# A two-layer kernel with exact float32 products: bank order of TensorE's weight products from step 4 on, and the order of the last tiles' parts on ScalarE and GpSimd

## Chip, core and metric

One core of one Trainium2 chip runs the whole program. The time is the device time of one execution in microseconds (us). Three executions of the kernel before took 328.77, 329.11 and 329.73 us; the median is 329.11 us.

## What is computed

Eight sequences of 256 tokens with 1024 features pass through two residual layers. The first layer quantises its 1024x1024 weight to a codebook of 8 levels after adding a rank-64 term. The second adds a dense 1024x1024 product and a rank-16 adapter that is picked per sequence.

```
lora_delta = lora_B @ lora_A * (32.0 / 64)
cb = codebook / clip(max(abs(codebook)), 1e-08)
wg = (weight + lora_delta).reshape(O, I // 128, 128)
normalized = wg / exp(scale_log)
idx = searchsorted((cb[:-1] + cb[1:]) * 0.5, normalized, side='left')
w = (cb[idx] - normalized) + normalized
x = x + x @ ((w * scale).reshape(O, I) + lora_delta).T
x = x + (x @ W + (x @ A[adapter]) @ Bm[adapter])
```

## The kernel before

**Two phases.** The kernel folds both layers into one matrix. In the first phase it forms the first layer's effective weight tile by tile, adds the identity to it, and multiplies it with the second layer's weight (`w`, also with the identity added) and with the adapters (`a1`). In the second phase it multiplies the eight sequences with the folded matrix, by a Strassen-like scheme of seven products on 512x512 blocks (`b11`, `b21`, `b22`, and `t1` to `t4`, which are sums and differences of blocks).

**Parts.** Each float32 operand is split into a high and a low part in TensorE's own 32-bit format. A product then takes three matmuls: high by high, high by low and low by high. ScalarE copies the high part, and GpSimd or VectorE subtracts it from the original for the low part.

**The 16 steps of the first phase.** `STEPS` is 16, `NJ` is 4, `LAST` is 15. Step k works on one tile of 128x512 values. `q = k // NJ` says which quarter of the output it belongs to and `j = k % NJ` which quarter of the sum. For each tile:

- TensorE makes the low-rank term (`delta_product`, L1259, 4 matmuls, five steps ahead), and ScalarE copies it out (`copy_delta`, L627).
- GpSimd adds and scales (`weigh` L507, `normalise` L514).
- ScalarE makes six comparison masks (`masks`, L636), and VectorE sums them up in PSUM (`count`, L962 and L967), corrects (L974, L980), and writes the finished tile `quan` in four pieces (`dequantise`, L993).
- ScalarE takes the tile's high part (`high_weff`, L645), GpSimd its low part (`low_weff`, L523).
- TensorE multiplies it: 24 matmuls of 512 columns into the four PSUM banks `acc[0..3]`, and 6 of 256 columns into `ps_u` (`accumulate_u`, L1277 to L1279).

After steps 3, 7 and 11 ScalarE copies the four banks out (`take_m`, L652, counted by the semaphore `m_raw`) and `ps_u` too (`take_ut`, L675, semaphore `ut_sb`). TensorE may not start a bank of the next quarter before that.

**Order of TensorE's matmuls.** There are two forms. `accumulate_by_parts(k)` runs all eight high by high matmuls over the four banks (L1323), then all eight high by low (L1332), and waits for the tile's low part only before the eight low by high (L1341). `accumulate(k)` waits for both parts first and then finishes one bank after the other (L1302 to L1304). Steps 0 to 3 and all others with `k % NJ != 3` have the first form, steps 7, 11 and 15 the second. `accumulate_u` stands behind the banks in the first form of step 4 on, ahead of them in the second.

**The end of the first phase.** Every engine takes its work from a list written out by hand, and each works strictly in that order. Behind step 13's parts stand, on GpSimd (L600 to L611): half of `t2` (`whole_t`, L547), the low part of tile 14, half of `t4` (L547), the low part of half of `b21` (L609), and the low part of tile 15. On ScalarE (L805 to L830): the first sequence's high part (`high_x`, L764), the blocks' high parts (`high_block`, L671) with the tiles' among them, and `high_s12` (L769). On VectorE (L1163 to L1197), behind `quan` of tile 15: sums of the sequence (L1065, L1068, L1081), low parts of it (`low_x`, L1056; L1087), `t3` (L1172), low parts of `b22` (L1178), of `s4` (L1097) and of `u` (`low_u`, L1048), and then the reading of the last four banks (`low_bank`, L1033). TensorE runs `turn_u(0)` (L1355) between steps 14 and 15 and `turn_u(1)` behind step 15, which waits for `low_u(0)`; then products 1 and 5 of the first sequence and `tokens_times_u` (L1403), which waits for VectorE's `low_u(1)` and ScalarE's copies of it.

**The second phase.** A batch is `product_1`, `product_6`, `product_7`, `tokens_times_u`, `product_5` and so on. `product_6` of the second sequence waits for VectorE's last sum of the first (`make_y21`, L1154).

## Time and profile before

| | |
|---|---|
| runs | 328.77, 329.11, 329.73 us (median 329.11) |
| profiled execution, its own time | 329.35 us |
| its span in the profile | 327.2 us, so 2.15 us lie around it |
| TensorE busy | 301.0 us (92%) |
| VectorE busy | 261.9 us (80%) |
| ScalarE busy | 169.8 us (52%) |
| GpSimd busy | 108.3 us (33%) |
| mean granted TensorE clock | 0.99 of full |

The busy times are means over the whole span. The first phase ends at about 144 us. GpSimd has nothing to do after that, and VectorE has most of its work before it. So the stages have to be read one by one: the views by stretch and the timelines of single engines say which engine waits where.

### The profile page before, as it was taken

The numbers are of one execution on the slowest core, as the hardware profiler recorded it, in microseconds if no ns is written. First come the engines' busy times: TensorE is split into PE (matmuls) and PEld (weight loads), VectorE is DVE, ScalarE is ACT, GpSimd is POOL, SyncE is SP. The second block draws the span as 40 slices with busy tenths as digits, with TensorE's granted clock in tenths as the row PEclk, the third lists the DMA queues.
The fourth block names the chain that finished last, engine by engine and source line by source line (L and its number), as shares of the span: only waits on it lengthen the run. The fifth ranks groups of instructions, "written<-read, shape, count | busy, mean of one in ns | idle before, by whom it ended". The sixth has DMA issues, their size and how long they took to land.

```text
span 327.2 us, 4541 instructions
## 1 busy us (share of the span) xinstructions
PE 301.0 (92%) x1402; PEld 247.3 (76%) x1402; DVE 261.9 (80%) x431; ACT 169.8 (52%) x273; POOL 108.3 (33%) x101
## 2 busy tenths in 40 slices
PE   1495799799999999799999999999999999999995
PEld 1384588588888878588878788888888888888884
DVE  6999999999999999999995956838839559468341
ACT  2898987977998892568042433223413332233100
POOL 0699999479599946700000000000000000000000
PEclk9999799799999999999999999999999999999999
DMA  6964100110014000050217072180360620811102
GB/s 179 366 219 159 47 33 0 65 35 32 32 35 130 31 2 0 0 187 7 64 65 251 8 251 70 64 240 16 122 198 0 223 97 4 280 37 64 66 32 97
DMA packets 13330, 31.17 MB, mean 95 GB/s; under 512 B 2306, under 2 KB 7682, under 8 KB 12290
## 3 DMA queue, kind: packets, MB, share of 16 engines
q1 hardware_dynamic: 13314, 30.98, 28.3%
q8 instruction: 7, 0.11, 0.1%
q14 instruction: 9, 0.07, 0.1%
HBM read 22.58 MB, written 8.39 MB: 95 GB/s over the span
## 4 chain that ended last, share of the span: by engine, by line
PE 71%; POOL 11%; DVE 7%; issue 4%; DMA 2%; ACT 2%; POOLq 1%; SPq 0%; ACTq 0%; DVEq 0%
PE acc L1417 10%; PE acc L1418 10%; PE acc L1416 10%; PE acc L1323 4%; PE q_ps L1416 4%; PE acc L1332 4%; PE q_ps L1418 4%; PE q_ps L1417 4%; PE ps_u L1403 4%; PE acc L1341 4%; POOL w_lo L490 3%; DVE q_ps L967 2%; PE acc L1422 2%; DMA x_raw<-xT 2%; PE acc L1302 2%
## 5 line engine op out<-in xcount | busy, mean ns | idle before, releaser
L967 DVE SCALAR_TENSOR_TENSOR q_ps<-mask,dcb,q_ps 128x512 f32<-128x512 uint8 x96 | 71.6, 746 | 1.7 <-ACT mask L636 0.5
L636 ACT ACTIVATE mask<-norm,negbrk 128x512 uint8<-128x512 f32 x96 | 61.5, 714 | 4.8 <-POOL norm L514 2.7
L1323 PE MATMUL acc<-w_hi,weff_hi 128*128 128x512 f32 x104 | 28.6, 413 | 2.9 <-ACT b_raw L652 2.0
L523 POOL TENSOR_TENSOR weff_lo<-quan,weff_hi 128x256 fp32r<-128x256 f32 x32 | 24.4, 784 | 16.8 <-ACT weff_hi L645 16.8
L1332 PE MATMUL acc<-w_lo,weff_hi 128*128 128x512 f32 x104 | 28.3, 418 | 0.0
L1341 PE MATMUL acc<-w_hi,weff_lo 128*128 128x512 f32 x104 | 26.9, 401 | 1.4 <-POOL weff_lo L523 1.4
L773 ACT ACTIVATE s_hi<-s_whole 128x512 fp32r<-128x512 f32 x8 | 5.0, 631 | 42.1 <-DVE s_whole L1075 42.1
L769 ACT ACTIVATE s_hi<-s_whole 128x1024 fp32r<-128x1024 f32 x8 | 8.5, 1060 | 33.1 <-DVE s_whole L1068 33.1
L1323 PEld LDWEIGHTS acc<-w_hi,weff_hi 128*128 128x128 f32 x104 | 19.0, 192 | 8.6 <-ACT b_raw L652 2.5
L1417 PE MATMUL acc<-t_lo,s_hi 128*128 128x512 f32 x64 | 25.4, 397 | 0.0
L1418 PE MATMUL acc<-t_hi,s_lo 128*128 128x512 f32 x64 | 25.2, 394 | 0.0
L1416 PE MATMUL acc<-t_hi,s_hi 128*128 128x512 f32 x64 | 25.1, 393 | 0.0
L1341 PEld LDWEIGHTS acc<-w_hi,weff_lo 128*128 128x128 f32 x104 | 19.8, 192 | 6.6 <-POOL weff_lo L523 1.9
L1332 PEld LDWEIGHTS acc<-w_lo,weff_hi 128*128 128x128 f32 x104 | 20.9, 202 | 5.0
L1056 DVE TENSOR_TENSOR x_lo<-x_raw,x_hi 128x1024 fp32r<-128x1024 f32 x16 | 21.7, 1359 | 2.6 <-ACT x_hi L764 2.6
L1259 PE MATMUL ps_d<-a_hi,b_hl 128*128 128x256 f32 x32 | 10.2, 336 | 13.8 <-DVE a_lo L874 6.7
L993 DVE SCALAR_TENSOR_TENSOR quan<-q_ps,scale,delta 128x128 f32<-128x128 f32 x64 | 21.5, 343 | 0.0
L764 ACT ACTIVATE x_hi<-x_raw 128x1024 fp32r<-128x1024 f32 x16 | 16.8, 1054 | 8.4 <-PE acc L1422 8.4
L490 POOL TENSOR_TENSOR w_lo<-stage,w_hi 128x1024 fp32r<-128x1024 f32 x8 | 19.0, 2399 | 0.0
L1259 PEld LDWEIGHTS ps_d<-a_hi,b_hl 128*128 128x128 f32 x32 | 7.0, 220 | 15.3 <-issue 13.7
L1117 DVE TENSOR_TENSOR u<-acc,p_copy 128x512 f32<-128x512 f32 x8 | 5.5, 692 | 16.3 <-PE acc L1418 16.2
L1124 DVE TENSOR_TENSOR u<-acc,u 128x512 f32<-128x512 f32 x8 | 5.5, 692 | 13.2 <-PE acc L1418 13.2
(171 smaller groups left out, 821.4 us busy)
## 6 DMA issues: line engine op xcount, KB each, us to landing
x_raw<-xT SPq DMA_DIRECT2D x8, 1024.0 KB, 5.7
y_out<-y SPq DMA_DIRECT2D x14, 512.0 KB, 2.8
stage<-w SPq DMA_DIRECT2D x8, 512.0 KB, 6.2
b_raw<-lora_b SPq DMA_DIRECT2D x64, 64.0 KB, 2.2
wraw<-weight SPq DMA_DIRECT2D x14, 256.0 KB, 2.9
y_out<-y SPq DMA_DIRECT2D x4, 256.0 KB, 2.0
stage<-weight SPq DMA_DIRECT2D x2, 256.0 KB, 6.8
stage<-lora_a SPq DMA_DIRECT2D x8, 64.0 KB, 2.7
```

The costliest lines, as they stand in the source:

```text
L490: g.tensor_tensor(split_to(piece, LOW_OF[piece[0]], rows), staged(piece, rows), split_to(piece, HIGH_OF[piece[0]], rows).bitcast(f32), ALU ...
L523: g.tensor_tensor(weff_lo[:, k % 3, t, :], quan[:, k % 3, row_tile(t)], weff_hi[:, k % 3, t, :].bitcast(f32), ALU.subtract).then_inc(weff_ ...
L636: a.activation(mask[:, k % 2, i, :], norm[:, k % NN, :], ACT.Sign, bias=negbrk[:, i + 1:i + 2]).then_inc(mask_ready, 1)
L967: v.scalar_tensor_tensor(out=bank, in0=mask[:, k % 2, n - 1, :], scalar=dcb[:, n:n + 1], in1=bank, op0=ALU.mult, op1=ALU.add).then_inc(sel ...
L993: v.scalar_tensor_tensor(out=quan[:, k % 3, block_of(t, g)], in0=q_ps[k % 2][:, block_of(t, g)], scalar=scale[:, c:c + 1], in1=delta[:, k ...
L1056: v.tensor_tensor(x_lo[:, rows, :], x_raw[:].rearrange("p (t s) -> p t s", t=DT)[:, rows, :], x_hi[:, rows, :].bitcast(f32), ALU.subtract) ...
L1323: t_.matmul(acc[2 * i + h][:], weff_hi[:, k % 3, t, i * P:(i + 1) * P], w_hi[:, j * OP + t, h * HB:(h + 1) * HB], start=first and t == 0, ...
L1332: t_.matmul(acc[2 * i + h][:], weff_hi[:, k % 3, t, i * P:(i + 1) * P], w_lo[:, j * OP + t, h * HB:(h + 1) * HB], start=False, stop=False)
L1341: last = t_.matmul(acc[2 * i + h][:], weff_lo[:, k % 3, t, i * P:(i + 1) * P], w_hi[:, j * OP + t, h * HB:(h + 1) * HB], start=False, stop ...
L1416: t_.matmul(bank, r_hi, hi[:, i, :], start=start and i == 0, stop=False)
L1417: t_.matmul(bank, r_hi, lo[:, i, :], start=False, stop=False)
L1418: last = t_.matmul(bank, r_lo, hi[:, i, :], start=False, stop=stop and i == KT - 1)
```

## The change

There are four edits: TensorE's form of the steps from 4 on, ScalarE's order around step 4, and the orders of ScalarE and of GpSimd at the end of the first phase.

```diff
 def accumulate(k):
+    weff_hi_wait(pe, k)
+    banks = [(i, h) for i in range(QI) for h in range(2)]
+    if k % NJ == NJ - 1 and k < LAST:
+        weff_lo_wait(pe, k)
+        accumulate_u(k)
+        for i, h in banks:
+            add_high(k, i, h)
+            add_low(k, i, h)
+    else:
+        for i, h in banks:
+            add_high(k, i, h)
+        weff_lo_wait(pe, k)
+        accumulate_u(k)
+        for i, h in banks:
+            add_low(k, i, h)
...
+def add_high(k, i, h):
+    q, j = k // NJ, k % NJ
+    if j == 0 and q:
+        pe.wait_ge(m_raw, 4 * (q - 1) + 2 * i + h + 1)
+    for n, w in enumerate((w_hi, w_lo)):
+        for t in range(OP):
+            t_.matmul(acc[2 * i + h][:], weff_hi[:, k % 3, t, i * P:(i + 1) * P],
+                      w[:, j * OP + t, h * HB:(h + 1) * HB], ...
...
 for k in range(4, STEPS):
...
-                if k % NJ == NJ - 1:
-                    accumulate(k)
-                else:
-                    accumulate_by_parts(k)
-                    accumulate_u(k)
+                accumulate(k)
@@ ScalarE, step 4
             masks(6, range(0, 2))
+            take_m(0, 0)
             high_weff(4)
-            masks(6, range(2, 4))
+            masks(6, range(2, 3))
+            take_m(0, 1)
+            masks(6, range(3, 4))
+            take_m(0, 2)
+            take_m(0, 3)
+            masks(6, range(4, NM))
             take_ut(0)
-            take_m(0, 0)
-            masks(6, range(4, NM))
-            for bank in range(1, 4):
-                take_m(0, bank)
@@ ScalarE, end of the first phase
                 high_x(0, kh)
+            high_weff(LAST - 1)
 
             weff_used_wait(act, LAST - 3)
             high_block(b21_hi, b21_raw, ROWS2, b21_hi_made)
             act.wait_ge(t_whole_g, 1)
             high_block(t2_hi, t2_raw, ROWS2, t2_hi_made)
-            high_weff(LAST - 1)
+            high_weff(LAST)
+            high_s12(0)
             weff_used_wait(act, LAST - 2)
             act.wait_ge(t_whole_g, 2)
             high_block(t4_hi, t4_raw, ROWS2, t4_hi_made)
-            high_weff(LAST)
-            high_s12(0)
@@ GpSimd, end of the first phase
             whole_t(t4_raw, b21_raw, t2_raw)
+            low_weff(LAST)
             pool.wait_ge(t_whole_g, 2)
             pool.wait_ge(b21_hi_made, 1)
             g.tensor_tensor(b21_lo[:, ROWS2, :], ...
-            low_weff(LAST)
```

From step 4 on a step that doesn't end a quarter runs the four high matmuls of a bank, then the next bank's, then `accumulate_u`, then the low matmuls bank by bank. Step 15 has this form as well. Steps 7 and 11 still wait for both parts first. The signal that a tile has been used moves from `accumulate_u` to the last low matmul, since that now ends the step. Steps 0 to 3 keep their order.

On TensorE at step 4 (`weff_hi` is the tile's high part, `m_raw` counts the banks that ScalarE has copied out) the rows before are these:

```order
L1323 MATMUL acc<-w_hi,weff_hi 128x512 [waits m_raw,weff_hi_ready]
L1323 MATMUL acc<-w_hi,weff_hi 128x512 [waits m_raw] x3
L1323 MATMUL acc<-w_hi,weff_hi 128x512 x4
L1332 MATMUL acc<-w_lo,weff_hi 128x512 x8
L1341 MATMUL acc<-w_hi,weff_lo 128x512 [waits weff_lo_ready]
L1341 MATMUL acc<-w_hi,weff_lo 128x512 x7
L1277 MATMUL ps_u<-weff_hi,a_hi 128x256 [waits ut_sb]
```

All four banks are asked for by the first four matmuls, and `ut_sb` (the copy of `ps_u`) by the step's last six. The rows now (one bank's group and the start of the next stand here, two more follow):

```order
L1295 MATMUL acc<-w_hi,weff_hi 128x512 [waits m_raw,weff_hi_ready]
L1295 MATMUL acc<-w_hi,weff_hi 128x512
L1295 MATMUL acc<-w_lo,weff_hi 128x512 x2
L1295 MATMUL acc<-w_hi,weff_hi 128x512 [waits m_raw]
...
L1279 MATMUL ps_u<-weff_hi,a_hi 128x256 [waits ut_sb,weff_lo_ready]
L1303 MATMUL acc<-w_hi,weff_lo 128x512 x8
```

The second bank is asked for four matmuls after the first.

On ScalarE at step 4 (`b_raw<-acc` is `take_m`, `mask` belongs to tile 6, `weff_hi` to tile 4):

```order
 L636 ACTIVATE mask<-norm,negbrk 128x512 x2
+L652 ACTIVATE b_raw<-acc 128x512
 L645 ACTIVATE weff_hi<-quan 128x256 x2
+L636 ACTIVATE mask<-norm,negbrk 128x512
+L652 ACTIVATE b_raw<-acc 128x512
+L636 ACTIVATE mask<-norm,negbrk 128x512
+L652 ACTIVATE b_raw<-acc 128x512 x2
 L636 ACTIVATE mask<-norm,negbrk 128x512 x2
 L675 ACTIVATE ut<-ps_u 128x256
-L652 ACTIVATE b_raw<-acc 128x512
-L636 ACTIVATE mask<-norm,negbrk 128x512 x2
-L652 ACTIVATE b_raw<-acc 128x512 x3
```

The four copies of the banks move ahead of the last masks and of `ut`; the first of them moves ahead of tile 4's high part.

On GpSimd at the end of the first phase (`t_raw` is half of `t4`, `b_lo` belongs to `b21`, `weff_lo` to tile 15):

```order
 L547 TENSOR_TENSOR t_raw<-b_raw,t_raw 128x1024 [waits t_whole_g,weff_used]
-L609 TENSOR_TENSOR b_lo<-b_raw,b_hi 128x1024 [waits b21_hi_made,t_whole_g]
 L523 TENSOR_TENSOR weff_lo<-quan,weff_hi 128x256 [waits weff_hi_ready,weff_used]
 L523 TENSOR_TENSOR weff_lo<-quan,weff_hi 128x256 [waits weff_hi_ready]
+L610 TENSOR_TENSOR b_lo<-b_raw,b_hi 128x1024 [waits b21_hi_made,t_whole_g]
```

The tile's low part and the block's change places.

## Rows read from the trace of the kernel before

**Rows 1.** Busy time by stretch; then granted clock, DMA share, GB/s.

```profile
62.00:63.00 1.00, 1.00 (x4) 0.72 (x4) 1.00 (x2) 1.00 (x2) 0.00 (x0) 0.50 0.29 97
64.00:72.00 8.00, 8.00 (x40) 6.65 (x39) 8.00 (x16) 5.72 (x11) 6.11 (x5) 0.96 0.01 3
128.00:144.00 16.00, 13.55 (x68) 11.14 (x68) 15.86 (x14) 7.70 (x12) 8.89 (x4) 1.00 0.11 33
152.00:160.00 8.00, 8.00 (x36) 6.44 (x35) 7.84 (x8) 2.46 (x5) 0.00 (x0) 1.00 0.25 66
```

**Rows 2.** TensorE's timeline, steps 4 and 5: start, duration, instructions, idle before.

```profile
58.32 0.47 PE L1323 MATMUL acc<-w_hi,weff_hi 128*128 128x512 f32 x1 [0.88 <-ACT b_raw L652]
59.93 3.22 PE L1323 MATMUL acc<-w_hi,weff_hi 128*128 128x512 f32 x7 [1.14 <-ACT b_raw L652]
62.95 2.79 PE L1332 MATMUL acc<-w_lo,weff_hi 128*128 128x512 f32 x8
...
68.64 2.03 PE L1323 MATMUL acc<-w_hi,weff_hi 128*128 128x512 f32 x8
```

**Rows 3.** ScalarE's timeline around step 4.

```profile
54.25 1.34 ACT L636 ACTIVATE mask<-norm,negbrk 128x512 uint8<-128x512 f32 x2 [2.21 <-POOL norm L514]
...
59.30 1.55 ACT L652 ACTIVATE b_raw<-acc 128x512 f32<-128x512 f32 x3
...
61.21 3.79 ACT L636 ACTIVATE mask<-norm,negbrk 128x512 uint8<-128x512 f32 x6
64.89 0.72 ACT L645 ACTIVATE weff_hi<-quan 128x256 fp32r<-128x256 f32 x2
```

**Rows 4.** VectorE's timeline: the fifth use of tile 6's masks.

```profile
60.31 0.75 DVE L967 SCALAR_TENSOR_TENSOR q_ps<-mask,dcb,q_ps 128x512 f32<-128x512 uint8 x1
```

**Rows 5.** TensorE's timeline, start of steps 13 to 15, and of `tokens_times_u`.

```profile
121.98 2.02 PE L1323 MATMUL acc<-w_hi,weff_hi 128*128 128x512 f32 x8
...
128.29 2.03 PE L1323 MATMUL acc<-w_hi,weff_hi 128*128 128x512 f32 x8
...
137.64 0.35 PE L1277 MATMUL ps_u<-weff_hi,a_hi 128*128 128x256 f32 x1 [2.45 <-POOL weff_lo L523]
...
149.95 0.28 PE L1403 MATMUL ps_u<-x_hi,u_st 128*128 128x256 f32 x1
```

**Rows 6.** GpSimd's last five groups of work, from its timeline.

```profile
122.23 2.42 POOL L547 TENSOR_TENSOR t_raw<-b_raw,t_raw 128x1024 f32<-128x1024 f32 x1 [0.44 <-PE ps_u L1279]
126.19 1.43 POOL L523 TENSOR_TENSOR weff_lo<-quan,weff_hi 128x256 fp32r<-128x256 f32 x2 [1.54 <-ACT weff_hi L645]
128.53 2.81 POOL L547 TENSOR_TENSOR t_raw<-b_raw,t_raw 128x1024 f32<-128x1024 f32 x1 [0.92 <-PE ps_u L1279]
131.42 3.27 POOL L609 TENSOR_TENSOR b_lo<-b_raw,b_hi 128x1024 fp32r<-128x1024 f32 x1
134.66 2.84 POOL L523 TENSOR_TENSOR weff_lo<-quan,weff_hi 128x256 fp32r<-128x256 f32 x2
```

**Rows 7.** ScalarE's timeline: tile 15's high part.

```profile
132.40 0.71 ACT L645 ACTIVATE weff_hi<-quan 128x256 fp32r<-128x256 f32 x2
```

**Rows 8.** VectorE's timeline at the end of the first phase.

```profile
126.42 1.12 DVE L993 SCALAR_TENSOR_TENSOR quan<-q_ps,scale,delta 128x128 f32<-128x128 f32 x4
...
128.99 3.44 DVE L1056 TENSOR_TENSOR x_lo<-x_raw,x_hi 128x1024 fp32r<-128x1024 f32 x1
...
138.50 1.21 DVE L1056 TENSOR_TENSOR x_lo<-x_raw,x_hi 128x1024 fp32r<-128x1024 f32 x1
...
141.38 0.68 DVE L1048 TENSOR_TENSOR u_lo<-ps_d,u_hi 128x512 fp32r<-128x512 f32 x1
...
144.86 0.69 DVE L1033 TENSOR_TENSOR b_lo<-acc,b_hi 128x512 fp32r<-128x512 f32 x1 [0.41 <-ACT b_hi L668]
```

**Rows 9.** VectorE's timeline: `make_y21` of the first sequence.

```profile
168.88 0.68 DVE L1154 TENSOR_TENSOR y<-acc,u 128x512 f32<-128x512 f32 x1
```

**Rows 10.** TensorE's timeline: `product_6` of the second sequence.

```profile
169.71 0.47 PE L1416 MATMUL acc<-t_hi,s_hi 128*128 128x512 f32 x1
```

More of the change, by code:

```diff
@@ L1280, in accumulate_u @@
                                      stop=last_step and t == OP - 1)
-                last.then_inc(ut_mm if last_step else weff_used, 1)
+                if last_step:
+                    last.then_inc(ut_mm, 1)
+                elif q == 0:
+                    last.then_inc(weff_used, 1)
+            def add_high(k, i, h):
[5 more added lines that the diff above has]
+                        t_.matmul(acc[2 * i + h][:], weff_hi[:, k % 3, t, i * P:(i + 1) * P],
+                                  w[:, j * OP + t, h * HB:(h + 1) * HB], start=j == 0 and n == 0 and t == 0,
+                                  stop=False)
@@ new lines, in add_low @@
+            def add_low(k, i, h):
+                j = k % NJ
+                for t in range(OP):
+                    last = t_.matmul(acc[2 * i + h][:], weff_lo[:, k % 3, t, i * P:(i + 1) * P],
+                                     w_hi[:, j * OP + t, h * HB:(h + 1) * HB], start=False,
+                                     stop=j == NJ - 1 and t == OP - 1)
+                if j == NJ - 1:
+                    last.then_inc(m_acc, 1)
+                elif k >= NJ and (i, h) == (QI - 1, 1):
+                    last.then_inc(weff_used, 1)
@@ L1308, in accumulate @@
-                if not last_step:
+                banks = [(i, h) for i in range(QI) for h in range(2)]
+                if k % NJ == NJ - 1 and k < LAST:
+                    weff_lo_wait(pe, k)
+                    accumulate_u(k)
+                    for i, h in banks:
[5 more added lines that the diff above has]
+                    weff_lo_wait(pe, k)
@@ L1309, in accumulate @@
                     accumulate_u(k)
+                    for i, h in banks:
+                        add_low(k, i, h)
             def accumulate_by_parts(k):
-                q, j = k // NJ, k % NJ
-                first = j == 0
+                banks = [(i, h) for i in range(QI) for h in range(2)]
                 weff_hi_wait(pe, k)
                 for t in range(OP):
-                    if q == 0:
-                        high_wait(pe, W[j * OP + t])
-                    for i in range(QI):
-                        for h in range(2):
-                            if first and t == 0 and q:
-                                pe.wait_ge(m_raw, 4 * (q - 1) + 2 * i + h + 1)
-                            t_.matmul(acc[2 * i + h][:], weff_hi[:, k % 3, t, i * P:(i + 1) * P],
-                                      w_hi[:, j * OP + t, h * HB:(h + 1) * HB], start=first and t == 0, stop=False)
+                    high_wait(pe, W[k * OP + t])
+                    for i, h in banks:
+                        t_.matmul(acc[2 * i + h][:], weff_hi[:, k % 3, t, i * P:(i + 1) * P],
+                                  w_hi[:, k * OP + t, h * HB:(h + 1) * HB], start=k == 0 and t == 0, stop=False)
@@ L1327, in accumulate_by_parts @@
                 for t in range(OP):
-                    if q == 0:
-                        low_wait(pe, W[j * OP + t])
-                    for i in range(QI):
-                        for h in range(2):
-                            t_.matmul(acc[2 * i + h][:], weff_hi[:, k % 3, t, i * P:(i + 1) * P],
-                                      w_lo[:, j * OP + t, h * HB:(h + 1) * HB], start=False, stop=False)
+                    low_wait(pe, W[k * OP + t])
+                    for i, h in banks:
+                        t_.matmul(acc[2 * i + h][:], weff_hi[:, k % 3, t, i * P:(i + 1) * P],
+                                  w_lo[:, k * OP + t, h * HB:(h + 1) * HB], start=False, stop=False)
                 weff_lo_wait(pe, k)
-                last_step = j == NJ - 1
-                if last_step:
+                if k == NJ - 1:
                     accumulate_u(k)
-                for i in range(QI):
-                    for h in range(2):
-                        for t in range(OP):
-                            last = t_.matmul(acc[2 * i + h][:], weff_lo[:, k % 3, t, i * P:(i + 1) * P],
-                                             w_hi[:, j * OP + t, h * HB:(h + 1) * HB], start=False,
-                                             stop=last_step and t == OP - 1)
-                        if last_step:
-                            last.then_inc(m_acc, 1)
+                for i, h in banks:
+                    add_low(k, i, h)
             def turn_u(half):
```

22 lines of the change are left out of this document (removed).

## The prediction, made blind
> **What bounds the kernel now.** I read the busy time by stretch first. From 64 to 72 us both TensorE and VectorE show 8.00 of 8.00 [rows 1], and it stays so, with gaps of a few tenths, to 128 us. From 128 to 144 us VectorE is busy 15.86 of 16.00 us but TensorE only 13.55, and from 152 to 160 us VectorE still shows 7.84 [rows 1]. So VectorE has no room until the second sequence; TensorE has three holes in front of that. Then I read the timelines of the engines at these holes.
>
> The first hole is step 4. TensorE waits 0.88 us and 1.14 us for ScalarE's copies of the banks [rows 2]. After that its clock is granted at 0.50 of full, the lower of its two levels, 1.2 GHz, for the stretch of 62 to 63 us [rows 1]: 7 matmuls take 62.95 - 59.93 = 3.02 us and 8 take 65.58 - 62.95 = 2.63 us [rows 2], while 24 of them and the 6 small ones take 128.29 - 121.98 = 6.31 us in step 13 [rows 5]. The second hole is step 15, which waits 2.45 us for GpSimd's low part of its tile [rows 5]. The third is small: `product_6` of the second sequence starts at 169.71 us [rows 10], just after VectorE's `make_y21` ends at 168.88 + 0.68 = 169.56 us [rows 9]. From there on the batches are TensorE's own. What counts for the end is therefore when VectorE reaches `make_y21`, and only then how early TensorE is.
>
> **Part 1: the banks at step 4.** The change adds no work and removes none; the number of matmuls is the same. Step 3's products end as before. Step 4 could start at 58.32 - 0.88 - 0.16 = 57.28 us, where the low-rank matmuls ahead of it end (0.16 us is what a matmul's record starts late by behind a wait). On ScalarE the copies of the banks take 1.55 / 3 = 0.5 us each [rows 3]. In the new order its list from 54.25 us [rows 3] on is: two masks, bank 0, tile 4's high part, a mask, bank 1, a mask, banks 2 and 3, two masks, `ut`. With 0.62 us a mask (3.79 / 6, [rows 3]) and 0.61 us for the high part, bank 0 is out at about 56.1 us, bank 1 at 57.8, bank 2 at 58.9, bank 3 at 59.4, `ut` at 60.9. TensorE asks for bank 1 four matmuls after its start, at 57.28 + 0.93 = 58.2 us, for bank 2 at 59.1, for bank 3 at 60.1 and for `ut` at 61.0. So no bank is waited for, the clock has no hole ahead of it, and step 4 ends at 57.28 + 6.31 = 63.6 us, not at the 68.16 us that lie 0.48 us of low-rank matmuls ahead of step 5 [rows 2].
>
> **What is late next.** ScalarE gets to tile 5's high part at the same time as before, 64.89 + 0.72 = 65.6 us [rows 3], since its list up to there has the same work. TensorE waits for it for about 1.6 us behind the low-rank matmuls, and starts step 5 at 65.7 us instead of 68.64 [rows 2]. The lead is then 2.9 us. From step 5 to step 13 nothing has to eat it: TensorE's pace is its own, ScalarE's and GpSimd's work on the tiles was waiting for TensorE's low-rank matmuls and comes earlier too, and VectorE's `quan` of tile 14 (124.2 us) is still ready before step 14 needs it at 125.0. Steps 13 and 14 would start at about 119.0 and 125.0 to 125.3 us, not at 121.98 and 128.29 [rows 5].
>
> **Part 2: ScalarE at the end.** Tile 15's `quan` is ready at 126.42 + 1.12 = 127.5 us [rows 8], but its high part starts only at 132.40 us [rows 7], behind `t4_hi`. In the new order it comes right behind `quan`, at 127.9 us. Queued behind it are `high_s12`, `t4_hi` and `b22_hi`, which are wanted from 130 us on by VectorE and later by TensorE; they fit.
>
> **Part 3: GpSimd at the end.** Its half of `t4` waits for step 13 and so starts 3 us earlier, at about 125.4 us. Now a row about sharing: GpSimd's half of `t2` takes 2.42 us beside PSUM work on VectorE, the half of `t4` 2.81, and the two pieces of a tile's low part 1.43 and 2.84 us [rows 6]. VectorE's `low_x` takes 3.44 us beside GpSimd and 1.21 alone [rows 8]. Written out, the start times agree with the two engines taking turns, one instruction each, whenever both read two operands of SBUF. So here each microsecond of GpSimd's work costs VectorE one. VectorE's list from 127.65 us to the end of `t3` at 138.50 us [rows 8] is 5.35 us of its own and about 5.5 us of GpSimd's.
>
> With the early start, GpSimd's `t4` is nearly through when VectorE comes to that list at 127.54. Taking turns from there: `t4` to 127.9, s1 to 128.5, low part 15 first piece to 129.1, s2 to 129.75, second piece to 130.4, `low_x` to 131.5, `b21` low part to 133.8, s4 to 134.4, s12 to 135.5, `t3` to 136.6. That is 138.50 - 136.6 = 1.9 us earlier. `low_bank`'s wait of 0.41 us [rows 8] goes as well, since step 15 will long be done. VectorE's gain is **2.3 us**. If the early start fails and GpSimd begins at 128.53 as before, the same count by turns ends `t3` at 138.75 us, and the gain is 0.41 - 0.25 = 0.16 us. These are the two bounds of this term; I take the first, because the lead at step 13 has to fall below 1 us to come near the second.
>
> **Part 4: step 15 on TensorE.** Its high matmuls need tile 15's high part only (127.9 us), its low ones the low part (130.4 us). It starts behind step 14 and `turn_u(0)` at about 131.8 us without a wait and ends at 138.1, where it ended at 144.03 before. The hole of 2.45 us is gone, but another opens: `turn_u(1)` waits for `low_u(0)`, which ended at 141.38 + 0.68 = 142.06 us [rows 8] and will end at 140.1. `tokens_times_u`, at 149.95 us before [rows 5], then starts at about 146.5: 3.4 us earlier. Of this only VectorE's 2.3 us reach the end, since `product_6` of the second sequence waits for `make_y21` at 169.56 - 2.3 = 167.3 us. The rest becomes a wait of 1.1 us there.
>
> **Sum.** The profiled execution took 329.35 us, 327.2 of it the span. 329.35 - 2.3 = 327.05, say **327.0 us**. That execution lies 0.24 us above the median of 329.11.
>
> **The clock.** Two new waits open, 1.6 us before step 5 and 2.1 us before `turn_u(1)`. The trace speaks both ways: two waits of 0.88 and 1.14 us were followed by half the clock, [rows 1, 2], and the one of 2.45 us at step 15 [rows 5] by none (128 to 144 us shows 1.00, [rows 1]). The lower level costs (3.02 + 2.63) - 15 x 0.233 = 2.2 us at most, with 0.233 us a matmul from 1.86 us for 8. After the second wait it would cost little, as TensorE has 1.1 us to spare. After the first it takes most of the lead. The Trainium skill, "TensorE: Matmul & The Clock Gate", section "HAM oscillation — how this bites in real kernels", says that waits between groups of matmuls make the clock fall again and again; by it the first rival below is the likelier, by the 2.45 us row it isn't.
>
> **Rivals.**
>
> *The lead is lost before step 13* (half the clock after the wait before step 5, or tiles' parts that come later than I count). With 1.7 us lost, GpSimd's `t4` starts at 127.1 us, ends at 129.5 and holds VectorE at its first sum: by turns `t3` ends at 138.2, and the gain is 0.3 + 0.41 = 0.7 us: **328.6 us**. For it: the row of 0.50; against it: 2.45 us without a fall. Chance 0.20.
>
> *The edit at step 4 does nothing* (TensorE still waits at the banks), and only step 15's wait goes. TensorE ends step 15 at 141.8 and meets VectorE at 142.06: 0.2 to 0.4 us, **329.0 us**. Against it: the copies are 0.4 us or more ahead of each bank. Chance 0.10.
>
> *VectorE is not what holds it*: its list shortens by more than counted, and TensorE's whole 3.4 us come through: **325.9 us**. Chance 0.07.
>
> *Slower.* VectorE sums mask 5 of tile 6 at 60.31 us [rows 4]. In the new order ScalarE has it ready at 60.0 us, a margin of 0.3 us; before, it was ready at 58.7. ScalarE now stands in line behind bank 0, which TensorE finishes at about 55.6 us. If step 3 ends later than traced by x, ScalarE's whole list shifts by x, and VectorE, which has no slack from there to the second sequence, loses x - 0.3. This decides from x = 0.3 on; with step 3 at half the clock x is 2.6 and more, the loss 2.3 us less what the end gives back (0.6): **330.8 us**. Against it: 8 matmuls of step 3 ran at the full rate. Chance 0.08.
>
> **How the numbers follow.** The forecast has 0.55 and, with 0.8 us for the count by turns on both sides, a range of its own of 326.2 to 327.9. The range that should hold 8 in 10 takes in the first rival and half of the second: 326.0 to 328.9. About 0.3% (1.0 us) is what a measurement of this kernel can tell from no change: faster is below 328.1. That has nearly the whole forecast, the third rival and a quarter of the first: 0.64. Within 0.3% lie the rest of the first, the second and a little of the others: 0.28. Slower: 0.08.
>
> **What would show it.** Right: no wait at a bank in step 4, TensorE's clock full there, step 5 at 65.7 us behind a wait for tile 5's high part, step 13 near 119 us, GpSimd's `t4` before 126, VectorE's `t3` done by 137, a wait of TensorE for `low_u(0)` of about 2 us, `make_y21` ending near 167.3. Wrong: a mask that VectorE waits for near 60 us, a clock of 0.50 behind step 5's wait, `t4` starting after 127.5, or `quan` of tile 15 later than 127.6.

## The result: 1.7 us faster, and the profile after

The changed kernel takes 328.08 us (median of 11 runs, 327.42 to 329.01), the kernel before 329.63 us (median of 11 beside them, 328.68 to 330.48). The ratio is 0.9948, with a 95% interval of 0.9926 to 0.9970: 0.5% faster. The forecast was 327.0 us, from a gain of 2.3 us; 1.55 us came between the medians, 1.7 us by the ratio and between the two profiled spans. The profiled execution of the changed kernel took 327.42 us, its span 325.5 us; the one of before had 329.35 and 327.2. In the changed file the lines lie a little lower; `quan` is L995, `make_y21` L1156, `turn_u` L1359, and steps 4 to 15 are L1295 (high part) and L1303 (low part).

TensorE's timeline of the kernel after at steps 4 and 5 answers to [rows 2] (start, duration, instructions, idle before):

```profile
57.09 0.63 PE L1295 MATMUL acc<-w_hi,weff_hi 128*128 128x512 f32 x2
...
61.75 2.02 PE L1303 MATMUL acc<-w_hi,weff_lo 128*128 128x512 f32 x8
63.61 0.28 PE L1261 MATMUL ps_d<-a_hi,b_hl 128*128 128x256 f32 x1
...
65.62 0.73 PE L1295 MATMUL acc<-w_hi,weff_hi 128*128 128x512 f32 x2 [1.37 <-ACT weff_hi L645]
```

No bank is waited for, and step 4 is over at 63.61 us. Step 5 starts 3.0 us earlier than in [rows 2]. ScalarE's timeline there, as in [rows 3]:

```profile
55.42 0.60 ACT L652 ACTIVATE b_raw<-acc 128x512 f32<-128x512 f32 x1
...
57.15 0.59 ACT L652 ACTIVATE b_raw<-acc 128x512 f32<-128x512 f32 x1
...
58.24 1.08 ACT L652 ACTIVATE b_raw<-acc 128x512 f32<-128x512 f32 x2
...
64.84 0.72 ACT L645 ACTIVATE weff_hi<-quan 128x256 fp32r<-128x256 f32 x2
```

The busy time by stretch of the same kernel (columns as in [rows 1]; the granted clock is the third number from the end) shows the full clock across step 4 and behind the wait before step 5, and TensorE busy 14.27 us from 128 to 144 us (13.55 before):

```profile
60.00:64.00 4.00, 4.00 (x23) 3.20 (x21) 4.00 (x8) 4.00 (x8) 1.04 (x1) 1.00 0.24 72
64.00:68.00 4.00, 2.63 (x13) 2.02 (x12) 4.00 (x9) 4.00 (x8) 2.25 (x3) 1.00 0.01 2
128.00:144.00 16.00, 14.27 (x72) 11.68 (x71) 15.86 (x15) 8.59 (x13) 6.67 (x4) 1.00 0.17 41
```

Two steps later a part of the lead is lost. TensorE's timeline, steps 7, 13, 15 and what follows, against [rows 5, 10]:

```profile
80.45 0.36 PE L1279 MATMUL ps_u<-weff_hi,a_hi 128*128 128x256 f32 x1 [1.00 <-POOL weff_lo L523]
...
120.06 0.63 PE L1295 MATMUL acc<-w_hi,weff_hi 128*128 128x512 f32 x2
...
133.03 0.71 PE L1295 MATMUL acc<-w_hi,weff_hi 128*128 128x512 f32 x2
...
141.31 0.63 PE L1359 MATMUL ps_d<-ident,ut 128*128 128x128 f32 x4 [1.73 <-DVE u_lo L1050]
...
147.63 0.36 PE L1403 MATMUL ps_u<-x_hi,u_st 128*128 128x256 f32 x1 [0.24 <-ACT u_st L795]
...
168.00 0.47 PE L1416 MATMUL acc<-t_hi,s_hi 128*128 128x512 f32 x1 [0.60 <-DVE y L1156]
```

GpSimd's timeline says why step 7 waits: it has no gap from 65.75 us to 82.7 us, and its low part of tile 7 (78.89 us) stands behind `low_b11` (L536), the low part of the first quarter's block, and the work on the next tile. Below it, the end of its list, which answers to [rows 6]:

```profile
73.30 2.42 POOL L536 TENSOR_TENSOR b_lo<-b_raw,b_hi 128x1024 fp32r<-128x1024 f32 x1
75.67 1.30 POOL L507 TENSOR_TENSOR norm<-delta,wraw 128x512 f32<-128x512 f32 x1
77.05 1.04 POOL L514 TENSOR_TENSOR norm<-norm,rscale 128x512 f32<-128x512 f32 x1
78.05 0.88 POOL L499 TENSOR_TENSOR delta<-delta,ident 128x128 f32<-128x128 f32 x2
78.89 1.42 POOL L523 TENSOR_TENSOR weff_lo<-quan,weff_hi 128x256 fp32r<-128x256 f32 x2
...
126.62 2.43 POOL L547 TENSOR_TENSOR t_raw<-b_raw,t_raw 128x1024 f32<-128x1024 f32 x1 [1.33 <-PE acc L1303]
128.98 2.35 POOL L523 TENSOR_TENSOR weff_lo<-quan,weff_hi 128x256 fp32r<-128x256 f32 x2
131.29 3.38 POOL L610 TENSOR_TENSOR b_lo<-b_raw,b_hi 128x1024 fp32r<-128x1024 f32 x1
```

VectorE's timeline over the same time and at `make_y21`, against [rows 8, 9]:

```profile
126.25 1.13 DVE L995 SCALAR_TENSOR_TENSOR quan<-q_ps,scale,delta 128x128 f32<-128x128 f32 x4
127.46 2.12 DVE L1067 TENSOR_TENSOR s_whole<-x_raw 128x512 f32<-128x512 f32 x1
129.62 1.12 DVE L1070 TENSOR_TENSOR s_whole<-s_whole,x_raw 128x512 f32<-128x512 f32 x1
130.66 1.76 DVE L1058 TENSOR_TENSOR x_lo<-x_raw,x_hi 128x1024 fp32r<-128x1024 f32 x1
132.34 2.88 DVE L1083 TENSOR_TENSOR s_whole<-x_raw,s_whole 128x512 f32<-128x512 f32 x1
...
137.61 1.22 DVE L1058 TENSOR_TENSOR x_lo<-x_raw,x_hi 128x1024 fp32r<-128x1024 f32 x1
...
141.68 2.47 DVE L1035 TENSOR_TENSOR b_lo<-acc,b_hi 128x512 fp32r<-128x512 f32 x4
...
167.18 0.68 DVE L1156 TENSOR_TENSOR y<-acc,u 128x512 f32<-128x512 f32 x1
```

The piece behind `t3` starts at 137.61 us instead of 138.50 (0.9 us); the 0.41 us wait in front of the last bank is gone (0.5 us between the starts behind it); and two waits of about 0.14 us each, before sums that read TensorE's banks near 161 and 164 us, are gone too. `make_y21` starts 168.88 - 167.18 = 1.70 us earlier, and the span is 1.7 us shorter.

### The profile page after: what moved, and what is told of

Its sections match the earlier page's. It is cut to its first block, busy times and chain, and to the rows that moved or that the text cites. A ratio compares the mean times of both kernels' runs of the same rounds, so it can differ in the third digit from the quotient of the medians.

```text
span 325.5 us, 4544 instructions
## 1 busy us (share of the span) xinstructions
PE 298.6 (92%) x1402; PEld 244.8 (75%) x1402; DVE 260.9 (80%) x431; ACT 170.3 (52%) x273; POOL 107.6 (33%) x101
## 4 chain that ended last, share of the span: by engine, by line
PE 44%; DVE 11%; issue 2%; DMA 2%; ACT 0%; ACTq 0%; DVEq 0%; SPq 0%
PE acc L1417 9%; PE acc L1418 9%; PE acc L1416 9%; PE ps_u L1403 4%; PE q_ps L1416 3%; PE q_ps L1417 3%; PE q_ps L1418 3%; PE acc L1422 2%; DMA x_raw<-xT 2%; DVE t_lo L1046 1%; DVE x_lo L1058 1%; DVE t_raw L1041 1%; DVE s_whole L1083 1%; DVE s_whole L1067 1%; DVE b_lo L1035 1%
## 5 line engine op out<-in xcount | busy, mean ns | idle before, releaser
L1303 PE MATMUL acc<-w_hi,weff_lo 128*128 128x512 f32 x128 | 33.5, 396 | 1.4 <-POOL weff_lo L523 1.4
L1295 PE MATMUL acc<-w_hi,weff_hi 128*128 128x512 f32 x96 | 30.4, 397 | 1.4 <-ACT weff_hi L645 1.4
L1295 PE MATMUL acc<-w_lo,weff_hi 128*128 128x512 f32 x96 | 30.2, 395 | 0.0
L1303 PEld LDWEIGHTS acc<-w_hi,weff_lo 128*128 128x128 f32 x128 | 23.2, 188 | 6.6 <-POOL weff_lo L523 1.9
L1058 DVE TENSOR_TENSOR x_lo<-x_raw,x_hi 128x1024 fp32r<-128x1024 f32 x16 | 20.1, 1254 | 2.6 <-ACT x_hi L766 2.6
L995 DVE SCALAR_TENSOR_TENSOR quan<-q_ps,scale,delta 128x128 f32<-128x128 f32 x64 | 21.5, 344 | 0.0
L1295 PEld LDWEIGHTS acc<-w_lo,weff_hi 128*128 128x128 f32 x96 | 18.0, 188 | 4.3
L1295 PEld LDWEIGHTS acc<-w_hi,weff_hi 128*128 128x128 f32 x96 | 17.3, 188 | 5.2 <-ACT weff_hi L645 1.6
L514 POOL TENSOR_TENSOR norm<-norm,rscale 128x512 f32<-128x512 f32 x15 | 15.8, 1053 | 0.9
```

The source lines that it names most:

```text
L995: v.scalar_tensor_tensor(out=quan[:, k % 3, block_of(t, g)], in0=q_ps[k % 2][:, block_of(t, g)], scalar=scale[:, c:c + 1], in1=delta[:, k ...
L1058: v.tensor_tensor(x_lo[:, rows, :], x_raw[:].rearrange("p (t s) -> p t s", t=DT)[:, rows, :], x_hi[:, rows, :].bitcast(f32), ALU.subtract) ...
L1295: t_.matmul(acc[2 * i + h][:], weff_hi[:, k % 3, t, i * P:(i + 1) * P], w[:, j * OP + t, h * HB:(h + 1) * HB], start=j == 0 and n == 0 and ...
L1303: last = t_.matmul(acc[2 * i + h][:], weff_lo[:, k % 3, t, i * P:(i + 1) * P], w_hi[:, j * OP + t, h * HB:(h + 1) * HB], start=False, stop ...
```

## Experiments

My theory was the prediction's: VectorE's list up to `make_y21` sets the end; it takes turns with GpSimd, so it matters when GpSimd starts its half of `t4` behind step 13. What I had to find out was which edit brings that, what ate the lead, and what the price of step 4 before had been.

### Each half of the change alone

`a_front` is the changed kernel with both orders at the end of the first phase and step 15's form put back:

```diff
@@ GpSimd, end of the first phase
-            low_weff(LAST)
             pool.wait_ge(t_whole_g, 2)
...
+            low_weff(LAST)
@@ ScalarE, end of the first phase
-            high_weff(LAST - 1)
...
             high_block(t2_hi, t2_raw, ROWS2, t2_hi_made)
-            high_weff(LAST)
-            high_s12(0)
+            high_weff(LAST - 1)
...
             high_block(t4_hi, t4_raw, ROWS2, t4_hi_made)
+            high_weff(LAST)
+            high_s12(0)
@@ TensorE
-                if k % NJ == NJ - 1 and k < LAST:
+                if k % NJ == NJ - 1:
```

> The changed kernel with step 15 in its old form and both orders at the end of the first phase (ScalarE's and GpSimd's) as before; only the edits at steps 4 to 14 are left. Theory (TensorE's lead from step 4 starts GpSimd's half of t4 early, VectorE's list by turns then ends earlier, and that sets the end): t4 starts near 126.6 us as in the changed kernel, TensorE waits again for the low part of tile 15 (about 2 us), t3 ends near 137.8 instead of 138.5, and the time is 1.2 us below the kernel before. Rival (the gain comes from step 15's wait alone): no gain, 0 us.

Measured: 327.73 us, ratio 0.9956 to its own runs of the kernel before (interval 0.9930 to 0.9982; so for all ratios below). `a_tail` is the reverse: the kernel before with only these lines the other way round (minus for plus), step 15 in the new form among them.

> Only the end of the first phase is changed: step 15's new form and both orders at the end; steps 4 to 14 on TensorE and ScalarE's order at step 4 as before. Theory: no lead at step 13 (122.0 us), t4 starts at 128.5 and VectorE's t3 ends at 138.5 or later, TensorE meets a wait for low_u(0): 0.2 to 0.4 us below the kernel before. Rival (step 15's wait is what was gained): 1.7 us below.

Measured: 328.58 us, ratio 0.9978 (0.9955 to 1.0002). More came than the 0.2 to 0.4 us expected, and its profile isn't the one expected: step 13 starts at 120.39 us, not near 122.0, and `t4` at 126.94, not at 128.5, although step 4 is the old one. Why, the section after next shows. `a_front` has the whole gain of the change, as far as the intervals tell (1.5 us between the medians, 1.2 expected). VectorE's timeline in it, from `t3` on:

```profile
136.47 1.22 DVE L1174 TENSOR_TENSOR t_raw<-b_raw 128x1024 f32<-128x1024 f32 x1
137.60 1.22 DVE L1058 TENSOR_TENSOR x_lo<-x_raw,x_hi 128x1024 fp32r<-128x1024 f32 x1
...
167.18 0.68 DVE L1156 TENSOR_TENSOR y<-acc,u 128x512 f32<-128x512 f32 x1
```

These are the changed kernel's starts to 0.01 us, although TensorE still waits there 1.53 us for tile 15's low part. The orders at the end change who of VectorE and GpSimd waits for whom, not the sum of their turns.

### Each edit at step 4 left out

`f_no_act4` is the changed kernel with ScalarE's old order at step 4; `g_no_peform` is the changed kernel with TensorE's old order of matmuls in steps 4 to 14.

```diff
@@ f_no_act4, ScalarE at step 4
-            take_m(0, 0)
             high_weff(4)
-            masks(6, range(2, 3))
-            take_m(0, 1)
-            masks(6, range(3, 4))
-            take_m(0, 2)
-            take_m(0, 3)
-            masks(6, range(4, NM))
+            masks(6, range(2, 4))
             take_ut(0)
+            take_m(0, 0)
+            masks(6, range(4, NM))
+            for bank in range(1, 4):
+                take_m(0, bank)
@@ g_no_peform, TensorE (accumulate_whole_parts has the matmuls in the order of the kernel before)
-                accumulate(k)
+                if k % NJ == NJ - 1:
+                    accumulate(k)
+                else:
+                    accumulate_whole_parts(k)
```

> The changed kernel with ScalarE's order at step 4 as before (the banks copied out late); TensorE's bank order and the end of the first phase stay changed. Theory: TensorE waits about 0.9 us for bank 0 and under 0.3 for the others, its clock stays full after so short a wait, step 4 ends at about 64.9 us, and step 5 starts at 65.6 to 65.9 as in the changed kernel, since it waits for tile 5's high part anyway: the same time, 0 to 0.3 us above the changed kernel. Rival (the order on ScalarE is needed for the gain): 1 us or more above it, or the clock at 0.50 after step 4's wait and 0.8 us above it.

> The changed kernel with TensorE's steps 4 to 14 in their old form (all four banks asked for by the first four matmuls); ScalarE's order at step 4, step 15's form and the end of the first phase stay changed. Theory: TensorE waits for bank 1 (out at 57.8) and bank 3 (59.3), some 1.3 us in all, its clock stays full, step 4 ends at about 65, step 5 starts at 65.7 to 66.0: 0 to 0.4 us above the changed kernel. Rival (the bank order is needed for the gain): 1 us or more above it.

Measured: `f_no_act4` 328.09 us (0.9966, 0.9948 to 0.9985), `g_no_peform` 328.30 us (0.9975, 0.9945 to 1.0006). Neither interval tells them from the change's 0.9948, nor `g_no_peform` from the kernel before; in the profiles either edit alone is enough (last column of the table below). `f_no_act4` still waits at the banks, `g_no_peform` less; this is TensorE's timeline of the first, and of the second:

```profile
58.00 0.70 PE L1293 MATMUL acc<-w_hi,weff_hi 128*128 128x512 f32 x2 [0.93 <-ACT b_raw L652]
59.62 0.73 PE L1293 MATMUL acc<-w_hi,weff_hi 128*128 128x512 f32 x2 [0.44 <-ACT b_raw L652]
```

```profile
57.60 0.50 PE L1359 MATMUL acc<-w_hi,weff_hi 128*128 128x512 f32 x1 [0.30 <-ACT b_raw L652]
58.69 1.91 PE L1359 MATMUL acc<-w_hi,weff_hi 128*128 128x512 f32 x6 [0.59 <-ACT b_raw L652]
```

Bank waits of 1.37 us and 0.89 us cost nothing here: they take the place of the changed kernel's wait of 1.37 us for tile 5's high part. Step 5 starts at 65.56 and 65.44 us, without a wait, against 65.62. In both the clock is 1.00 from 60 to 64 us. That pointed at the half clock, not the waits, as the price of step 4 before.

### The kernel before, profiled again

To see whether the fall of the clock belongs to the kernel before, I profiled it three times more.

> The kernel before, unchanged, profiled once more. In its first profile TensorE's clock fell behind the two waits at step 4 (0.65 in the stretch of 60 to 64 us); in the kernel with only the end of the first phase changed the same two waits (0.88 and 1.15 us) stood and the clock stayed at 1.00. Theory: the price of step 4 in the kernel before is mostly the half clock behind the waits, and it doesn't come in every execution. Without it the lead at step 13 is 1.6 us larger than in the first profile, GpSimd's half of t4 starts near 126.9 us instead of 128.5, make_y21 starts near 167.5 us instead of 168.9 and the execution takes about 328.1 us; with it 128.5, 168.9 and 329.3 as in the first profile. Rival: the waits alone set it, and make_y21 starts near 168.9 us whatever the clock does.

> The same kernel again, for a further execution: the start of make_y21 goes with the clock of the stretch of 60 to 64 us (near 167.5 us with 1.00, 168.9 us with 0.65), by the theory; by the rival it doesn't.

> The same kernel a third time: as for the two above, make_y21 near 167.5 us where 60 to 64 us shows a clock of 1.00, near 168.9 us where it shows about 0.65; by the rival near 168.9 us in both.

The stretch of 60 to 64 us in the first and in the second of them (columns as above):

```profile
60.00:64.00 4.00, 4.00 (x16) 2.81 (x17) 4.00 (x9) 4.00 (x8) 1.04 (x1) 1.00 0.22 68
```

```profile
60.00:64.00 4.00, 4.00 (x11) 2.92 (x11) 4.00 (x8) 4.00 (x9) 0.80 (x1) 0.57 0.20 68
```

And the matmuls behind the second bank wait, again first and second:

```profile
59.89 2.40 PE L1323 MATMUL acc<-w_hi,weff_hi 128*128 128x512 f32 x7 [1.15 <-ACT b_raw L652]
```

```profile
59.58 3.47 PE L1323 MATMUL acc<-w_hi,weff_hi 128*128 128x512 f32 x7 [1.14 <-ACT b_raw L652]
```

The waits are the same, the clock isn't. `make_y21` starts at 167.50 us in the first, as expected, and at 168.56 and 168.19 in the other two, where 168.9 was expected. The profiled executions side by side, all but those of the later experiments on GpSimd; the last column is the time from the start of `quan` of tile 15 to the start of `make_y21`. No expectation was written for this column; it takes out most of the scatter of `quan`, which starts anywhere in 0.6 us (126.10 to 126.68 us) without going with the edits:

| kernel | clock, 60 to 64 us | GpSimd's `t4` starts | `quan` 15 to `make_y21` |
|---|---|---|---|
| before | 0.65 | 128.53 | 42.46 |
| n_before_2 | 0.57 | 128.13 | 42.45 |
| n_before_3 | 0.57 | 128.43 | 41.52 |
| n_before_1 | 1.00 | 126.94 | 41.06 |
| a_tail | 1.00 | 126.94 | 41.08 |
| h_fill | 1.00 | 127.18 | 41.04 |
| g_no_peform | 1.00 | 126.68 | 41.15 |
| f_no_act4 | 1.00 | 126.35 | 40.83 |
| a_front | 1.00 | 126.63 | 40.88 |
| after | 1.00 | 126.62 | 40.93 |

The execution of before without the fall has VectorE's stretch at 41.06 us, within 0.13 us of the changed kernel's 40.93. It also has `a_tail`'s `make_y21` (167.50 us in both). What the change removes is the half clock behind step 4: it costs 1.4 us of this stretch in two of the three executions that have it (42.46 and 42.45 against 41.06), and 0.5 us in the third. In the third `quan` is late (126.67 us), `t4` starts 1.76 us behind it and not 2.11 as in [rows 6, 8], and GpSimd got it in at once (2.42 us, not 2.81), so that step 15 waited 1.53 us and not 2.45. So the column isn't free of the scatter of `quan`, and the price depends on how the two lists meet.

That the change is worth nearly nothing where the clock holds has a second part, which the column hides. These are step 5 and GpSimd's low part of tile 7 in n_before_1:

```profile
67.04 2.02 PE L1323 MATMUL acc<-w_hi,weff_hi 128*128 128x512 f32 x8
```

```profile
78.94 1.43 POOL L523 TENSOR_TENSOR weff_lo<-quan,weff_hi 128x256 fp32r<-128x256 f32 x2
```

Step 5 starts 1.4 us later than in the changed kernel (65.62 us), but tile 7's low part at the same time (78.89 us), since GpSimd's list is without a gap in both. The changed kernel brings its 1.4 us to step 7 and loses most of it there; 0.3 us is left at `t4`. No run has `low_b11` moved in the kernel before, so what the edits at step 4 are worth with the full clock and without that wait isn't measured.

How often the clock falls can be read in part from the mean granted clock on record with each run. In the thirteen profiled executions it goes with the number of stretches in which the clock was low: 1.00 with none (`a_front`, `c_b21_late`, `d_both`), 0.993 to 0.995 with one, 0.989 and 0.990 with two (before, n_before_2), one of them at 60 to 64 us. The other lies between 32 and 44 us, where both kernels can have it. Of the 55 runs of the kernel before beside the experiments 37 have 0.990 or less; of the 68 runs of kernels with one or both edits at step 4 (the change, `a_front`, `b_b11_later`, `c_b21_late`, `d_both`, `f_no_act4`, `g_no_peform`) 2 have, both over 3 us longer than their kernel's median. By time: the kernel before takes 329.5 and 329.4 us (medians in its two sets) where the mean is 0.990 or less, and 328.3 and 328.8 us elsewhere. `a_tail`, with the old step 4, has 0.990 or less in 4 of 12 runs, 329.2 us against 328.1 in the others; that this is fewer than in the kernel before may be chance. So the fall at step 4 comes in most runs of the kernel before and goes with 0.7 to 1.2 us. The 328.3 and 328.8 us of its other runs are still 0.2 to 0.7 us above the changed kernel's 328.08; some of them may have had their one low stretch at step 4, as n_before_3 did.

The own times of the three, 328.58, 328.91 and 328.76 us, lie closer together than their `make_y21`. That of n_before_1 came out 0.5 us above what was expected of it. This is VectorE's timeline in it, at the third sequence's first sum:

```profile
177.38 0.69 DVE L1075 TENSOR_TENSOR s_whole<-x_raw 128x512 f32<-128x512 f32 x1 [2.54 <-DMA x_raw<-xT]
```

It waits 2.54 us for the sequence's transfer, where the kernel after waits 2.00 us and the other executions of before 1.91 to 1.97; this goes through to `product_6`'s last part and the end. What makes that transfer later I haven't found.

### A filled wait

`h_fill` is the kernel before with six matmuls more in front of step 4. They write bank 0, whose next matmul starts it anew.

```diff
+                                if k == 4 and i == 0 and h == 0:
+                                    for n in range(6):
+                                        t_.matmul(acc[0][:], weff_hi[:, k % 3, 0, 0:P], w_hi[:, 0, 0:HB],
+                                                  start=True, stop=True)
```

> The kernel before, with six matmuls of 512 columns added at step 4 behind the wait for bank 0; they write bank 0, which the step's first matmul then starts anew, so they add work and change no result. They lie in the wait for bank 1. Theory (the cost of step 4 is the half clock that follows its waits, about 1.7 us of TensorE, not the waits): the granted clock stays at 1.00 after them, step 5 starts near 67.0 us instead of 68.6, GpSimd's t4 near 126.9, and the time is 1.2 to 1.5 us below the kernel before, with more work. Rival (the waits themselves are the cost, and the clock comes with them by chance): no gain or slightly slower.

Measured: 328.32 us, ratio 0.9974 (0.9948 to 1.0001); the clock was 1.00 and the stretch 41.04 us, like n_before_1. The gain is 0.8 us, less than the 1.2 to 1.5 us expected, and its interval touches no change; one profile with the full clock proves little, since n_before_1 has it without the filling. The mean clocks say more: 0.990 or less in 1 of the 12 runs of `h_fill`, against 19 of the 29 runs of the kernel before beside them. So work put into the wait, with nothing else changed, keeps the clock up in most runs: this, and not the time, is the direct evidence that the wait brings the fall. The transfer of above came late here too (2.25 us).

### Where the lead goes

`b_b11_later` is the changed kernel with `low_b11` one tile later on GpSimd:

```diff
-                if p in (8, 12):
+                if p in (9, 12):
                     low_b11(p // NJ - 2)
```

> The changed kernel, with one move on GpSimd: the low part of the first half of b11 (2.4 us) comes behind the low part of tile 7 instead of ahead of it. Theory (the lead of 2.9 us fell to 1.9 because step 7 waited 1.0 us for that low part, and each microsecond of lead at step 13 is one for VectorE's list): no wait at step 7, step 13 starts near 119.0, t4 near 125.6, t3 ends near 136.6, time 1.0 us below the changed kernel, 2.7 below the kernel before. Rival (the lead is eaten again at another step, or isn't what counts): as the changed kernel, 1.7 us below.

Measured: 326.69 us, ratio 0.9927 (0.9905 to 0.9949); that is 1.4 us below the changed kernel by the medians, 0.7 us by the ratios, where 1.0 was expected. GpSimd's timeline has tile 7's low part first now; below it, its `t4`, and VectorE's first sum and `make_y21`:

```profile
77.23 1.44 POOL L523 TENSOR_TENSOR weff_lo<-quan,weff_hi 128x256 fp32r<-128x256 f32 x2 [0.86 <-ACT weff_hi L645]
78.63 2.40 POOL L536 TENSOR_TENSOR b_lo<-b_raw,b_hi 128x1024 fp32r<-128x1024 f32 x1
...
125.18 2.43 POOL L547 TENSOR_TENSOR t_raw<-b_raw,t_raw 128x1024 f32<-128x1024 f32 x1
...
127.32 0.83 DVE L1067 TENSOR_TENSOR s_whole<-x_raw 128x512 f32<-128x512 f32 x1
...
165.76 0.69 DVE L1156 TENSOR_TENSOR y<-acc,u 128x512 f32<-128x512 f32 x1
```

TensorE doesn't wait at step 7, `t4` starts 1.44 us earlier than in the changed kernel, and VectorE's first sum takes 0.83 us instead of 2.12. `make_y21` moves by 1.42 us. The lead that step 7 lost was worth about what the theory says.

### The turns of VectorE and GpSimd

`c_b21_late` is the changed kernel with GpSimd's low part of `b21` held back until VectorE's last sum of the list (`s_whole`, L1078):

```diff
+            pool.wait_ge(s3_made, 1)
             g.tensor_tensor(b21_lo[:, ROWS2, :], b21_raw[:, ROWS2, :], b21_hi[:, ROWS2, :].bitcast(f32),
```

> The changed kernel, with GpSimd's low part of b21 held back until VectorE has made s3, so that it runs beside VectorE's reading of PSUM and not beside its sums in SBUF. No work is added. Theory (VectorE and GpSimd take turns on instructions with two SBUF operands, and VectorE's list sets the end): s4 takes 0.7 us instead of 2.9, t3 ends near 135.5 us instead of 137.6, make_y21 near 165.9, and the time is 2.0 us below the changed kernel, 3.7 below the kernel before. Rival (VectorE's list only seems to set the end; TensorE or ScalarE is just behind it): less than 0.5 us below the changed kernel.

Measured: 325.50 us, ratio 0.9901 (0.9867 to 0.9936); 2.6 us below the changed kernel by the medians, where 2.0 was expected. From VectorE's and GpSimd's timelines:

```profile
132.42 0.68 DVE L1084 TENSOR_TENSOR s_whole<-x_raw,s_whole 128x512 f32<-128x512 f32 x1
...
165.05 0.69 DVE L1157 TENSOR_TENSOR y<-acc,u 128x512 f32<-128x512 f32 x1
...
139.80 2.42 POOL L611 TENSOR_TENSOR b_lo<-b_raw,b_hi 128x1024 fp32r<-128x1024 f32 x1 [8.39 <-DVE s_whole L1078]
```

The same sum took 2.88 us beside GpSimd's subtraction and takes 0.68 us without it: 2.20 us, nearly the length of that subtraction, which runs in 2.42 us while VectorE reads PSUM (3.38 us before, with its own wait in it). The stretch from `quan` to `make_y21` falls from 40.93 to 38.63 us. The Trainium skill, "SBUF — State Buffer", section "Who interferes with whom", says that a VectorE instruction with two SBUF inputs contends with a GpSimd instruction that reads SBUF, for a shared pair of ports that is locked exclusively, and that a VectorE instruction with at most one SBUF input, outside its 2-port modes, doesn't. These rows agree, both with the 2.88 us and with the undisturbed 2.42 us.

### Both

`d_both` has the edits of `b_b11_later` and `c_b21_late`.

```diff
-                if p in (8, 12):
+                if p in (9, 12):
...
+            pool.wait_ge(s3_made, 1)
```

> Both moves on GpSimd in the changed kernel: b11's low part behind tile 7's (2.4 us below the kernel before when alone) and b21's low part held back until s3 is made (3.3 to 3.8 us below it when alone). Theory (both shorten VectorE's list at its start and end, and that list still sets the end): t4 starts near 125.3 us, t3 ends near 134.1, and the time is 1.2 us below that with b21's move alone, 5.0 us below the kernel before. Rival (with b21's move TensorE or ScalarE is the limit): no more than 0.3 us below b21's move alone.

Measured: 324.61 us, ratio 0.9861 (0.9812 to 0.9910), the fastest of all: 4.5 us below the kernel before, where 5.0 was expected. The stretch is 37.40 us (39.65 with the first alone, 38.63 with the second alone). In the stretch the first edit brings 1.23 us beside the second and 1.28 us alone, so the two add up: one moves GpSimd's `t4` out of VectorE's list at its start, the other the low part of `b21` at its end. In the medians the first brings 1.4 us alone and 0.9 us beside the second. The starts of `make_y21` differ in the same way, 1.42 and 1.07 us, and there it is the scatter of `quan`: 0.14 us earlier with the first edit alone (126.25 to 126.11), 0.16 us later beside the second (126.42 to 126.58).

## Why the prediction was nearly right

The measured 328.08 us lies in the range of 326.0 to 328.9, but just outside the forecast's own range (326.2 to 327.9) and nearer to the first rival's 328.6 than to 327.0. Of the 1.1 us between forecast and median, about 0.8 is gain that didn't come, and 0.3 is that the forecast starts from an execution of 329.35 us while the kernel before had a median of 329.63 beside the changed one. The gain was counted from a profile in which the clock fell at step 4. By luck that was the commoner kind of execution: in n_before_1 the lead at step 5 would have been 1.4 us and not 3.0.

**What bounds the kernel.** Right. In every kernel `make_y21` on VectorE and the end move together: the time from its start to the end of the span is 158.3 us before (327.2 - 168.88), in the changed kernel, in `b_b11_later` (324.2 - 165.76 = 158.4), `c_b21_late` (158.3) and `d_both` (158.3). It is longest where the third sequence came late (158.9 in n_before_1, 158.7 in `h_fill`); elsewhere it is 158.2 to 158.5.

**Part 1, step 4.** Right. ScalarE's banks are out at 56.0, 57.7 and 59.3 us (56.1, 57.8, 59.4 were predicted), step 4 ends at 63.6 us as predicted, step 5 starts at 65.62 (65.7), and the lead is there. What the text didn't say is how much of the price was the clock: it wrote the 2.2 us of the half clock as a part of the hole, and the runs show that, with the wait at step 7, it was the part that counted. Without the fall GpSimd's `t4` of the kernel before starts at 126.94 us, 0.3 us behind the changed kernel's.

**"From step 5 to step 13 nothing has to eat it."** This step failed. Step 7 waits 1.00 us for GpSimd. The reason given, that GpSimd's work had been waiting for TensorE and comes earlier too, holds for the work on tiles but takes no account of the extra blocks between it, `low_b11` (2.42 us) above all, which made GpSimd's list full from 65.75 us to behind tile 7's low part. The lead falls from 3.0 to 1.9 us, step 13 starts at 120.06 us and not 119.0, `t4` at 126.62 and not 125.4. `b_b11_later` shows the rest of the argument: with the wait gone step 13 starts at 118.63 us, `t4` at 125.18 us and the piece behind `t3` at 136.18, where 136.6 was predicted, 0.3 us of the difference being `quan`.

**Part 2 and the order of Part 3.** Tile 15's high part is ready at 126.97 + 0.85 = 127.8 us (127.9 predicted) and TensorE no longer waits for its low part, but neither is worth anything (`a_front` against the change, and `a_tail` against n_before_1: 41.08 and 41.06 us). The sum didn't credit them, and said so: only VectorE's gain reaches the end.

**Part 3, the turns.** Right in kind and nearly in size. The term of 1.9 us came out as 0.9: `t4`, starting 1.2 us later than counted, held VectorE's first sum for 1.4 us (2.12 us against 0.69), where 0.4 was counted. The 0.41 us came whole (0.5), and 0.3 us of small waits were not in the sum. Together 1.7 where 2.3 stood.

**Part 4.** The new waits came as forecast: 1.73 us for `low_u(0)` (2.1), 0.60 us at `product_6` (1.1), and `tokens_times_u` at 147.63 us (146.5).

**The clock and the rivals.** Neither of the new waits lowered it: 1.00 from 64 to 68 us and from 128 to 144 us. The prediction cited the Trainium skill, "TensorE: Matmul & The Clock Gate", section "HAM oscillation — how this bites in real kernels", for the clock falling again behind waits; that section's waits are longer, so it spoke less for the first rival than the prediction took it to, and these two waits, of 1.37 and 1.73 us, were not such a case. The first rival (the lead is lost before step 13) came in part, by the second of its two reasons, a tile's part that comes later than counted: 1.1 us of lead was lost, not 1.7, to GpSimd and not to the clock. The second had the wrong reason, but its core was closer than its chance: in an execution in which the clock holds, the edits at step 4 do nearly nothing while `low_b11` stands where it does. The slow rival didn't come: ScalarE's list wasn't shifted, and VectorE doesn't wait for a mask near 60 us.

**Open.** Why the clock falls behind the same two waits in three executions of the kernel before and not in a fourth. The executions differ in an earlier stretch as well: in n_before_1 and `a_tail`, which held the clock, it had been low between 32 and 36 us (0.57), in the first profile of before and in n_before_2 between 36 and 44 us, in n_before_3 in neither. Five executions are too few to make an order of it. The share of the gain that is the clock's is read from mean clocks and times of whole runs, not from profiles of them: a mean with one low stretch doesn't say which one it was. What makes the third sequence's transfer late is open too.

## What to carry over

A hole costs nothing in itself where the engine, or one that feeds it, would be waited for soon after anyway; ask what comes behind it (here the half clock, and then GpSimd's full list) before it is priced. A lead is only as long as the fullest list that feeds it: before it is counted through several steps, each feeding engine has to be written out with its extra work, not with the work on tiles alone. Where VectorE bounds and GpSimd works beside it on SBUF, the microseconds are won by moving GpSimd's work to where VectorE reads PSUM, not by reordering it within the shared stretch.

## What the runs showed of the hardware

- Two waits of 0.88 to 0.90 and 1.14 to 1.15 us, 0.5 us of matmul between them, were followed by the clock's lower level (0.50 from 61 to 63 us) in n_before_2 and n_before_3 and by none in n_before_1 and `a_tail`. In the first profile of before, with waits of 0.88 and 1.14 us, the clock was low too (0.65 from 60 to 64 us). A single wait of 2.53 us, in n_before_2 at step 15, was followed by none, as in [rows 1, 5].
- The same kernel with the same waits so has two timings 1.4 us apart inside one stretch (42.46 and 41.06 us). By one profile of the kernel before, the change is worth 1.5 us or 0.1 us of that stretch, by which execution was caught.
- Filling the second of the two waits with six matmuls left 1 of 12 runs with a mean clock of 0.990 or less, where 19 of 29 had it.
- Beside GpSimd's subtraction of 128x1024, a VectorE sum of 128x512 took 2.88 us against 0.68 alone, and GpSimd's subtraction 3.38 against 2.42, the time in which each waited for the other included.
